# Last two steps of attention and routing rearranged, with a fourth bank for turned scores and fewer matmuls that only keep TensorE busy

## The diff under test

- In the loop, the marks of the chosen experts (`hot`, `picked`) are made in slot (2, 1) of a step, not in slot (1, 3).
- In the last closing step, `places(B - 1)` takes the position of `row_turned(G - 2)`, which moves behind the last weighted values. `last_weighted` makes the row sums (`ps_l`) ahead of the output (`ps_o`), with a semaphore of its own for the sums, on which the last reciprocal waits.
- `logits(G - 2)` and its routing move behind the last reciprocal on VectorE; marks, gates and places of pair B follow `x_scaled(G - 1)`.
- After the loop the third bank of `ps_s` becomes a fourth bank of turned scores; the small s results alternate over the other two.
- `warm` counts: (12, 1, 4, 12) become (2, 14, 1, 5, 24), each of them one matmul of 128 x 128; at the start of the second block 8 become 2.
- The second block uses the identity of the first and no longer makes one.

```diff
-WARM = 8
+WARM = 2
-WARMS = (12, 1, 4, 12)
+WARMS = (2, 14, 1, 5, 24)
...
+        def s_at(k):
+            return ps_s[(k - 1) % 3] if k <= s_main else ps_s[(k - s_main - 1) % 2]
+        def t_at(k):
+            return ps_t[(k - 1) % 3] if k <= t_main else (ps_t + ps_s[2:])[(k - t_main - 1) % 4]
...
# ScalarE, closing steps
                         exps(G - 4)
                         exps(G - 3)
-                        row_turned(G - 2)
...
+            row_turned(G - 2)
             exps(G - 2)
             row_turned(G - 1)
             exps(G - 1)
...
# VectorE, loop
-                        if (c, i) == (1, 3) and pair_in(s):
+                        if (c, i) == (2, 1) and pair_in(s):
                             n = (s - 7) // 2 + 1
                             dve.wait_ge(rt["topi"], n * 2)
                             nc.vector.tensor_tensor(hot[:],
...
# VectorE, the last reciprocal
-                dve.wait_ge(pv_done, 4 * (g + 1))
+                if g < G - 1:
+                    dve.wait_ge(pv_done, 4 * (g + 1))
+                else:
+                    dve.wait_ge(l_done, 1)
...
# VectorE, after places_out(B - 1, ...)
+            reciprocal(G - 1)
+            weighed(G - 1)
+            rows_added(G - 1)
             logits_out(G - 2)
             experts_picked(B, lg[(B - 1) % 2], 0, 1)
+            x_scaled(G - 1)
+            experts_marked(B, 0, 1)
             last, final = before[(B - 1) % 2], before[B % 2]
             dve.wait_ge(rt["counted"], B - 1)
             nc.vector.tensor_tensor(last[:, 1, :], last[:, 0, :], picked[:, 0, :], ALU.add).then_inc(rt["before"], 1)
-            reciprocal(G - 1)
-            weighed(G - 1)
-            rows_added(G - 1)
+            gates_found(B, G - 2, 0, 1)
             places_out(B, (B - 1) % 2, 0, 1)
-            x_scaled(G - 1)
-            gates_found(B, G - 2, 0, 1)
             logits_out(G - 1)
             experts_picked(B + 1, lg[(B - 1) % 2], 1, 2)
+            experts_marked(B + 1, 1, 2)
...
# TensorE
+            def last_weighted():
+                pe.wait_ge(t_free, t_turn["t", G - 1, NC4 - 1, HPG - 1])
+                held = probs[(4 * G - 1) % 3]
+                for h in range(HPG):
+                    hd = slice(HD * h, HD * h + HD)
+                    done = nc.tensor.matmul(ps_l[hd, :], ones[:, 0:HD], held[:, h, :], start=False, stop=True)
+                done.then_inc(l_done, 1)
+                for h in range(HPG):
+                    hd = slice(HD * h, HD * h + HD)
+                    done = nc.tensor.matmul(ps_o[hd, :], vt[(G - 1) % 4][:, NC4 - 1, hd], held[:, h, :],
+                                            start=False, stop=True)
+                done.then_inc(pv_done, 1)
...
                         if c == 3:
-                            row_turned(G - 2)
+                            pe.wait_ge(rt["before"], B - 1)
+                            places(B - 1, 0, 2)
                     turned_logits(g, c, 2)
                     turned_logits(g, c, 3)
-            pe.wait_ge(rt["before"], B - 1)
-            places(B - 1, 0, 2)
+            last_weighted()
+            row_turned(G - 2)
+            pe.wait_ge(dve_const, 4)
+            warm(WARMS[0])
             logits(G - 2)
-            weighted(G - 1, NC4 - 1)
+            warm(WARMS[1])
+            row_turned(G - 1)
             pe.wait_ge(rt["counted"], B - 1)
             pe.wait_ge(rt["picked"], B)
             places(B, 0, 1)
-            pe.wait_ge(dve_const, 4)
-            warm(WARMS[0])
-            row_turned(G - 1)
-            warm(WARMS[1])
+            warm(WARMS[2])
             logits(G - 1)
-            warm(WARMS[2])
+            warm(WARMS[3])
...
# TensorE, second block
-            pe.wait_ge(ident_ready, 1)
```

More of the change, by code:

```diff
@@ L83, in bank_turns @@
                     s_turn["r", s - 4] = len(s_turn) + 1
+    main = len(s_turn), len(t_turn)
     for g in (G - 2, G - 1):
@@ L93, in bank_turns @@
                         t_turn["x2t", G - 3] = len(t_turn) + 1
-                    if c == 3 and g == G - 1:
-                        t_turn["x2t", G - 2] = len(t_turn) + 1
                 t_turn["t", g, c, i] = len(t_turn) + 1
+    t_turn["x2t", G - 2] = len(t_turn) + 1
     t_turn["x2t", G - 1] = len(t_turn) + 1
@@ L100, in bank_turns @@
         s_turn[key] = len(s_turn) + 1
-    return s_turn, t_turn
+    return s_turn, t_turn, main
 def attention_and_dispatch(nc, x_rows, ctx_rows, klen, wg, out_rows, disp, totals, fill, spare,
-                           w1, w2, raw, raw_ld, xin, first_ld):
-    s_turn, t_turn = bank_turns()
+                           w1, w2, raw, raw_ld, xin, first_ld, ident):
+    s_turn, t_turn, (s_main, t_main) = bank_turns()
     with ExitStack() as stack:
@@ L115, in sems @@
             return [sem(f"{name}{i}") for i in range(n)]
-        ident = sb("ident", [P, P])
         ones = sb("ones", [P, P])
@@ L211, in attention_and_dispatch @@
         nmax_done = sem("nmax_done"); nmax_hi = sem("nmax_hi"); nmax_ready = sem("nmax_ready"); nmax_turned = sem("nmax_turned")
-        pv_done = sem("pv_done"); o_scaled = sem("o_scaled"); o_saved = sem("o_saved"); l_saved = sem("l_saved")
+        pv_done = sem("pv_done"); l_done = sem("l_done"); o_scaled = sem("o_scaled"); o_saved = sem("o_saved"); l_saved = sem("l_saved")
         l_ld = sems("l_ld", 2); r_ld = sems("r_ld", 2)
@@ L223, in attention_and_dispatch, with last_turn @@
             "over", "place", "chosen", "rowf", "rowd", "rowi", "gate")}
+        def s_at(k):
+            return ps_s[(k - 1) % 3] if k <= s_main else ps_s[(k - s_main - 1) % 2]
+        def t_at(k):
+            return ps_t[(k - 1) % 3] if k <= t_main else (ps_t + ps_s[2:])[(k - t_main - 1) % 4]
+        def last_turn(bank, main):
+            return max(k for k in range(main - 2, main + 1) if (k - 1) % 3 == bank)
         def by_dim(rows, g):
@@ L449, in powers @@
                     act.wait_ge(pv_done, n - 2)
-                nc.scalar.activation(probs[n % 3][:, i, :], ps_t[(k - 1) % 3][:], ACT.Exp).then_inc(t_free, 1)
+                nc.scalar.activation(probs[n % 3][:, i, :], t_at(k)[:], ACT.Exp).then_inc(t_free, 1)
             def values(g):
@@ L457, in values @@
                 nc.scalar.activation(vt[g % 4][:].rearrange("p c (h d) -> p c d h", h=HPG),
-                                     ps_t[(k - 1) % 3][:].rearrange("p (c d h) -> p c d h", c=NC4, h=HPG),
+                                     t_at(k)[:].rearrange("p (c d h) -> p c d h", c=NC4, h=HPG),
                                      ACT.Copy).then_inc(t_free, 1)
@@ L475, in row_turned @@
                     act.wait_ge(s_done, s_turn["logits", g - 2])
-                nc.scalar.activation((x2t if g % 2 == 0 else qf)[:], ps_t[(k - 1) % 3][:], ACT.Copy).then_inc(t_free, 1)
+                nc.scalar.activation((x2t if g % 2 == 0 else qf)[:], t_at(k)[:], ACT.Copy).then_inc(t_free, 1)
             def exps(g):
@@ L501, in _ @@
                                 act.wait_ge(s_done, s_turn["lp", s - 1])
-                            nc.scalar.activation(x2t[:], ps_t[(k - 1) % 3][:], ACT.Copy).then_inc(t_free, 1)
+                            nc.scalar.activation(x2t[:], t_at(k)[:], ACT.Copy).then_inc(t_free, 1)
                         if i == 1 and c == 2 and live(s - 1):
@@ L667, in _ @@
                                 dve.wait_ge(nmax_ready, s - 1)
-                            nc.vector.tensor_reduce(nmax[s % 2][:, i, c:c + 1], ps_s[(k - 1) % 3][:], AX, ALU.max,
+                            nc.vector.tensor_reduce(nmax[s % 2][:, i, c:c + 1], s_at(k)[:], AX, ALU.max,
                                                     negate=True).then_inc(s_free, 1)
@@ L761, in _ @@
                             dve.wait_ge(s_done, k)
-                            done = nc.vector.tensor_copy(lg[g // 2 % 2][:, g % 2, :], ps_s[(k - 1) % 3][:, 0:E])
+                            done = nc.vector.tensor_copy(lg[g // 2 % 2][:, g % 2, :], s_at(k)[:, 0:E])
                             done.then_inc(lg_saved, 1)
@@ L767, in _ @@
                             dve.wait_ge(s_done, k)
-                            pos = ps_s[(k - 1) % 3][:, 2 * E:4 * E].rearrange("p (h e) -> p h e", h=2)
+                            pos = s_at(k)[:, 2 * E:4 * E].rearrange("p (h e) -> p h e", h=2)
                             nc.vector.tensor_tensor(over[:], pos, e_cap[:].unsqueeze(1).to_broadcast([P, 2, E]), ALU.is_ge
@@ L784, in _ @@
                             dve.wait_ge(o_saved, g + 1)
-                            nc.vector.tensor_tensor(o_sb[g % 2][:], ps_s[(k - 1) % 3][:], o_sb[g % 2][:], ALU.mult
+                            nc.vector.tensor_tensor(o_sb[g % 2][:], s_at(k)[:], o_sb[g % 2][:], ALU.mult
                                                     ).then_inc(s_free, 1)
@@ L810, in weighed @@
                     else:
+                        dve.wait_ge(pv_done, 4 * G)
                         dve.wait_ge(x1_ready, g - 1)
@@ L831, in logits_out @@
```

(46 more changed lines are left out.)

## What the kernel has to compute

```python
# x, ctx: (16, 256, 512) f32; klen: (16,) ints
# attention: 8 heads of 32 rows (256 / 8), 512 queries and keys; keys and values are both ctx
x = x + softmax(SCALE * log(klen) * q.T @ k) applied to v     # q = layernorm(x), k = v = ctx
# experts: S = 4096 tokens of 512, E = 8, top 2, capacity C = 1280 rows for each expert
t = layernorm(x)
probs = softmax(t @ Wg)
gate_vals, expert_idx = top_k(probs, 2)
pos = running count of each expert's rows, in the order of tokens    # rows at pos >= C are dropped
h = relu(dispatched @ w1)          # (8, 1280, 512) @ (8, 512, 2048)
y = h @ w2                         # (8, 1280, 2048) @ (8, 2048, 512)
x = x + sum over the 2 choices of gate * y
```

## Baseline

| | |
|---|---|
| time, median of 3 runs | 2188.07 us |
| profiled execution | 2195.01 us (span 2193.3 us) |
| TensorE busy | 2126.4 us, 97% of the span |
| VectorE / ScalarE / GpSimd busy | 1023.5 / 714.8 / 474.2 us |
| mean granted clock of TensorE | 0.993 |
| attention and routing, with the closing steps | until about 686 us |
| experts | from there to the end |

### Its profile

How to read it: one execution, slowest core, us unless ns; L and a number is a source line. 1 busy time by engine, 2 the same in 40 slices (tenths; PEclk the granted TensorE clock), 3 DMA queues, 4 the chain that set the end, 5 groups by cost and what they waited for, 6 DMA issues and landing times. The chain is left out here.

```text
span 2193.3 us, 27045 instructions
## 1 busy us (share of the span) xinstructions
PE 2126.4 (97%) x10157; PEld 1515.5 (69%) x10157; DVE 1023.5 (47%) x1908; ACT 714.8 (33%) x1216; POOL 474.2 (22%) x595
## 2 busy tenths in 40 slices
PE   3999999999998999999999999999999999999997
PEld 1444444444447888878888888888888788888776
DVE  5688788878765434224423423332432342343211
ACT  1666666666652312112212212211221221132110
POOL 3334434343422210210301111031030102101101
PEclk9999999999998999999999999999999999999999
DMA  9767777777735345222613522522341252341101
GB/s 146 160 164 152 170 166 184 160 169 171 157 116 142 110 83 126 52 40 78 137 20 72 129 52 40 126 66 40 103 109 21 60 127 49 56 120 35 15 8 19
DMA packets 183893, 216.58 MB, mean 99 GB/s; under 512 B 39731, under 2 KB 111419, under 8 KB 183740
## 3 DMA queue, kind: packets, MB, share of 16 engines
q1 hardware_dynamic: 154128, 173.21, 34.3%
q0 software_dynamic: 22240, 37.92, 8.9%
q10 hardware_dynamic: 7372, 3.42, 0.7%
HBM read 113.93 MB, written 68.29 MB: 83 GB/s over the span
## 5 line engine op out<-in xcount | busy, mean ns | idle before, releaser
L1549 DVE SCALAR_TENSOR_TENSOR hlo<-ps_h,hhi 128x512 fp32r<-128x512 f32 x256 | 177.0, 691 | 934.1 <-ACT hhi L1426 934.1
L1426 ACT ACTIVATE hhi<-ps_h 128x512 fp32r<-128x512 f32 x256 | 153.8, 601 | 1126.5 <-PE ps_h L1691 1126.5
L1689 PE MATMUL ps_h<-xhi,w1hi 128*128 128x512 f32 x1024 | 404.1, 395 | 2.6 <-PEq L1272 1.4
L1710 PE MATMUL ps_y<-w2hi,hlo 128*128 128x512 f32 x1024 | 404.0, 394 | 0.7 <-issue 0.7
L1708 PE MATMUL ps_y<-w2hi,hhi 128*128 128x512 f32 x1024 | 403.8, 394 | 0.7 <-DVE hlo L1549 0.7
L1690 PE MATMUL ps_h<-xlo,w1hi 128*128 128x512 f32 x1024 | 404.5, 395 | 0.0
L1709 PE MATMUL ps_y<-w2lo,hhi 128*128 128x512 f32 x1024 | 404.4, 395 | 0.0
L1691 PE MATMUL ps_h<-xhi,w1lo 128*128 128x512 f32 x1024 | 404.0, 394 | 0.0
L668 DVE TENSOR_REDUCE nmax<-ps_s 128x1 f32<-128x512 f32 x512 | 335.2, 680 | 123.0 <-PE ps_s L1043 119.0
L450 ACT ACTIVATE probs<-ps_t 128x512 f32<-128x512 f32 x512 | 278.0, 603 | 191.5 <-PE ps_t L994 154.9
L1689 PEld LDWEIGHTS ps_h<-xhi,w1hi 128*128 128x128 f32 x1024 | 192.2, 188 | 50.6 <-issue 4.0
(11 more groups left out here) (194 smaller groups left out, 2016.7 us busy)
## 6 DMA issues: line engine op xcount, KB each, us to landing
raw<-in_L_ffn_w SPq DMA_DIRECT2D x128, 512.0 KB, 4.8
qst<-qhi SPq DMA_DIRECT2D x64, 256.0 KB, 5.7
xin<-dispatched SPq DMA_DIRECT2D x60, 256.0 KB, 5.8
kst<-khi SPq DMA_DIRECT2D x52, 256.0 KB, 6.5
xt<-in_x SPq DMA_DIRECT2D x32, 256.0 KB, 3.1
ct<-in_ctx SPq DMA_DIRECT2D x32, 256.0 KB, 4.2
qst<-qlo SPq DMA_DIRECT2D x32, 256.0 KB, 7.0
xres<-in_x SPq DMA_DIRECT2D x32, 256.0 KB, 4.4
```

What stands on the lines that cost most here:

```text
L1426: nc.scalar.activation(hhi[k % 2][:], ps_h[k % 3][:], ACT.Relu).then_inc(hhi_ready, 1)
L1549: nc.vector.scalar_tensor_tensor(hlo[k % 2][:], ps_h[k % 3][:], 0.0, hhi[k % 2][:].bitcast(F32), ALU.max, ALU.subtract).then_inc(h_ready, 1)
L1689: nc.tensor.matmul(to, w1hi[:, c, fs], xhi[n % 2][:, c, :], start=(c == 0), stop=False)
L1710: done = nc.tensor.matmul(ps_y[b][:], hlo[k % 2][:, bs], w2hi[:, f, :], start=False, stop=(f == NF - 1))
```

## Expected

The prediction took TensorE to bound both long parts, its matmuls unchanged, and sought the gain in the closing chain: 1.0 + 1.5 + 0.5 = 3.0 us, with 0.6 us more, giving 2184.4 us, range 2180.8 to 2187.6.

## Timing with the edit

The kernel needs nearly the same time, 0.33% less.

The changed kernel takes 2181.23 us (median of 8 runs) beside 2187.29 us before (8 runs): a ratio of 0.9967, 95% interval 0.9955 to 0.9979: 6 us less by the medians, about 7 us by the ratio. The profiled execution took 2179.50 us (span 2177.8 us).

A forecast was written before the change was run, and what follows sets the result against it.

The forecast's parts named there:

- within 0.2%: Whole kernel: the measured time lies within 0.2% of before, chance 0.58; faster by over 0.2% had 0.38, slower 0.04.
- the move of the two marks on VectorE: Loop: worth 0, at most 1 us either way, as TensorE waits only 2.9 us for maxima from 200 to 620 us.
- The closing steps: From the last turned scores to the first expert matmul, where TensorE idles or runs filler: 3.6 us off in all.
- Row sums ahead of the output: Closing chain: sums ahead of the output, logits and places out of the way of the last reciprocal, 1.0 us off.
- the fourth bank and fewer waits: Closing steps: a fourth bank and fewer waits for ScalarE take off 0.6 us more.
- The clock held for the last turn, logits and places: Closing chain: 28 filler pieces ahead of the turn hold the clock; turn, logits and places give back about 1.5 us.
- Less filler ahead of the second block: Second block's start: 4 filler pieces let the turn start 1.5 us sooner, a lower clock takes back 1.0 us; net 0.5 us.
- The way to a slower kernel: Last filler: 48 pieces at the lower clock delay the second block and slow its first matmuls; 3.5 us lost, 2190.5 us.

## Review

### Why the prediction was wrong in size

I forecast 2184.4 us with "within 0.2%" as the likeliest case; measured were 2181.23 us and a ratio of 0.9967, a change of about 7 us by the ratio where I had 3.7. That 2181.23 us still lies inside my range (2180.8 to 2187.6) is owed to its width, and not to the terms of my sum: the largest cause stood in it at nothing.

**Main cause: GpSimd held up the marks, and the move took them out of its way. This is where I went wrong.** I had valued the move of the two marks on VectorE (`hot` and `picked`, operations of 128x32 and 128x16) at 0, at most 1 us either way. Moved alone, by one edited line, it makes the kernel faster by a ratio of 0.9976 (0.9966 to 0.9986), about 5 us. In their old place, slot (1, 3) of a step that routes a pair, `hot` took 1.23 us and `picked` 1.19 us, each ending 0.04 to 0.05 us behind a 128x512 operation of GpSimd (1.28 us each) that had started just before it; away from GpSimd they take 0.18 and 0.17 us. In the steps compared, the next maximum started 2.96 us behind the one before it (347.00 to 349.96) where it took 1.31 us after the move (340.80 to 342.11), and TensorE, with three banks of scores, lost 0.6 us of the step: 20.0 against 19.4 us. In the trace of before 11 of 13 routing steps had it, which would make 6.6 us.

Three runs separate this from a slot that is just too full. With the marks moved, two further operations of their form in slot (1, 3), with two SBUF inputs each, brought the time back to 1.0011 of before and lasted mostly 1.23 and 1.19 us. Two sums there instead, with one input each and the same waits, lasted 0.18 and 0.19 us and left the time at 0.9959 (four runs). And with the marks where they had been, but GpSimd made to wait for them, the kernel took 0.9976 of before, the gain of the move. In that run the hold only moved: a small addition behind them, `before`, now lasted up to 1.20 us instead of 0.15 in 11 of 13 steps. But the two maxima that TensorE needs next were done by then, and the steps took 19.4 us. So the cost lies in what stands behind the held operation, and not in the hold as such.

Which operations are held is open in part. Two inputs against one is what the two runs with further operations suggest, but the kind of operation changed with it, and a conversion with a single input (`tok`, 128x32) was held at the start of the kernel too: 1.10 us, ending 0.03 us behind a GpSimd operation of 128x512.

The Trainium skill, "SBUF — State Buffer", section "SBUF: two separate sides", says that VectorE and GpSimd share a pair of ports as an exclusive lock, taken for the whole instruction by whichever starts first, and that two kinds of VectorE operations fall under it: those in a 2-port mode, and those with two SBUF inputs, these against a GpSimd operation that reads SBUF. The traces agree for the marks, which have two inputs: GpSimd started at 347.49, the mark at 347.59, and it ended at 348.82, right behind GpSimd's 348.77. Whether the conversion was in such a mode, no trace shows.

**Why I missed it.** I bounded the move by TensorE's listed waits for maxima, 2.9 us from 200 to 620 us. By that list alone up to 2.9 us were to be had, and I put at most 1 us without a reason: the nine waits stand in the nine steps of that stretch in which a mark was held, and all nine are gone after the move. Nor was the list a bound. In one step it has 0.33 us, counted from the end of the matmul ahead; but the score started 0.49 us later than after the move, took 0.10 us longer itself, and everything behind it in the step was 0.6 us late. The duration of the mark itself was in the trace: 1.23 us for 32 elements, beside 0.19 us for the same shape after the loop. I did not set the two side by side.

**The closing steps: two terms near in size, the third used up by the clock.** I expected 3.6 us in all. With the marks left where they were, the rest of the change gave a ratio of 0.9979 (0.9967 to 0.9990), about 4.6 us (2 to 7). Its trace has 4.2 us up to the first expert matmul, of which the next nine matmuls gave 1.6 us back: 2.6 us. By terms, in that trace:
- Row sums ahead of the output: 1.0 us expected, and 0.6 us more for the fourth bank and fewer waits; from the loop's last spread of the reciprocals (`shares`) to the last reciprocal 38.21 to 37.10 us, 1.1 us for all of it. No run separates them.
- The clock held for the last turn, logits and places: 1.5 us expected; from the last normalised row to the end of the dispatch 11.25 to 9.68 us, 1.6 us. With 2 matmuls of filler in place of 14 ahead of the turn it was 11.83 us and the kernel 0.9993 of before (0.9983 to 1.0002), so this term hangs on the filler: the new order of turn, logits and places alone gained nothing in that stretch.
- Less filler ahead of the second block: 1.5 us less 1.0 us for a lower clock expected; from the block's start to the first expert matmul 6.74 to 5.25 us, all of the 1.5 us. The clock took it back behind that point: TensorE had been idle for 3.24 us ahead of the block, the granted clock fell to 0.50 from 688 to 690 us, and the first nine expert matmuls took 3.73 us instead of 2.17, 1.6 us lost. Net nothing, where I had 0.5 us. The identity that is no longer made changed together with this filler, and no run separates the two.

**The way to a slower kernel** came true in part. I had the last 48 pieces outlast the dispatch at the lower clock. In the profiled run of the changed kernel they took 8.50 us and the second block began 0.3 us behind them; from the dispatch to the block it was 4.70 us instead of 4.13 us. That costs 0.6 us, not 3.5 us, and the first expert matmuls ran at the full level behind them (2.17 us for nine). Its other half, first expert matmuls at the lower clock, came where the last filler had run at the full level and ended 3.24 us ahead of the block, in the run with the marks left in place.

**How the parts add up.** 0.9976 times 0.9979 is 0.9955, at the edge of the interval of the whole change (0.9955 to 0.9979), which was measured in another session. The profiled run of the changed kernel shows one reason why the whole may be less: its closing part, with the first nine expert matmuls, was only 1.2 us shorter than before, since the granted clock was 0.57 from 643 to 647 us, with the weighted values at 1.93 and 1.90 us instead of 1.07 and 1.04 us, and again low from 662 to 677 us. How long the clock stays up differs between runs of one kernel. The mean granted clock of the 8 runs of the changed kernel was 0.994 to 0.997: the three at 0.997 took 2174.18 to 2180.64 us, the four at 0.994 and 0.995 took 2179.50 to 2184.54 us. With the marks left in place it was 0.994 to 0.998 in 12 runs, 2183.03 to 2186.83 us for the five at 0.997 and above and 2185.73 to 2193.50 us for the five at 0.995 and below. The 29 runs of the kernel before beside them had 0.992 to 0.994, and the 10 runs with 2 matmuls of filler in place of 14 had 0.993 to 0.995. So the filler goes with a higher clock in many runs and not in all. Why it fell in the profiled run at 643 us stays open.

### What to carry to other kernels

A small VectorE operation that lasts many times what its shape takes elsewhere in the same trace may be held up by another engine: look at GpSimd's row at the same microsecond, and compare the ends. Its time counts as busy and appears in no list of VectorE's waits. Further on it showed as a wait of TensorE, but with 0.33 of the 0.59 us that it cost, so a list of waits puts no upper bound on what a move on another engine is worth; here the length of the repeated step, by step type, showed all of it. Either partner can be moved: the small operation behind the next urgent work, or the wide one behind a wait. The second way can pass the hold on to the next small operation; what matters is that no urgent work stands behind that one.

Where filler keeps the clock up, look also at the first matmuls behind it. In one trace the last filler ran at the full level, ended 3.24 us ahead of the next part, and the lower clock fell on the first expert matmuls (1.6 us). In two traces with the same short filler at the start of the next part, but without that idle stretch, it did not.

### What the runs showed that I had not expected

- An operation of 128x32 can take 1.23 us instead of 0.18 us, all booked as VectorE's busy time; VectorE's busy time fell by 15 us for the same 1908 instructions.
- Two marks in a row each met one of GpSimd's two operations (1.23 and 1.19 us), so a chain of two small operations took 2.4 us.
- A held operation can cost nothing: `before` at 1.18 us instead of 0.15, and the step at 19.4 us.
- An idle stretch of 3.62 us left TensorE at the lower of its two levels (1.2 GHz; the windows behind it show 0.64 and 0.51), and one of 0.95 us behind 28 pieces of filler did not. After an idle stretch of 3.24 us ahead of the second block the fall came late, onto the first nine expert matmuls (most of them 0.63 us instead of 0.39).
